# Three weighted neighbour rows summed ahead of the attention product of a sparse graph layer

## What was changed

The first three places of a tile are summed by weight ahead of the product, in `SUM`: ScalarE writes place 0 times its weight, VectorE adds place 1 and then place 2. TensorE turns `SUM` into `bZ` with a matmul in transpose mode against the identity, and adds places 3 and 4 and the chunk to it as before. The diagonals of the first three places are no longer made, and those of places 3 and 4 move from VectorE to ScalarE. Some semaphores are merged.

```diff
-        DG = sb("DG", [P, 2, CH, P])
+        DG = sb("DG", [P, 2, CH - SUMMED, P])
+        SUM = sb("SUM", [P, 2, D])
...
# VectorE
-            def diagonal(t, k):
-                if k == ADIAG:
-                    expd.wait(v, t)
-                    if t >= 2:
-                        zt_ps.wait(v, t - 2)
-                diag.by(V.tensor_scalar(DG[:, t % 2, k, :], ident[:], EX[:, t % 2, k:k + 1], None, ALU.mult))
+            def add_second(t):
+                sum_a.wait(v, t)
+                sum_b.by(V.scalar_tensor_tensor(SUM[:, t % 2, :], HJ[:, t % SLOTS, 1, :], EX[:, t % 2, 1:2], SUM[:, t % 2, :], ALU.mult, ALU.add))
+
+            def add_third(t):
+                sum_b.wait(v, t)
+                diag.by(V.scalar_tensor_tensor(SUM[:, t % 2, :], HJ[:, t % SLOTS, 2, :], EX[:, t % 2, 2:3], SUM[:, t % 2, :], ALU.mult, ALU.add))
...
             def weighted_matrix(t):
                 wedge.wait(v, t)
-                diag.by(V.tensor_scalar(DG[:, t % 2, KD, :], RT[:, t % RING, :], WE[:, t % 2:t % 2 + 1], None, ALU.mult))
+                if t >= 2:
+                    zt_ps.wait(v, t - 2)
+                diag.by(V.tensor_scalar(DG[:, t % 2, KD - SUMMED, :], RT[:, t % RING, :], WE[:, t % 2:t % 2 + 1], None, ALU.mult))
...
-                for k in range(ADIAG, KD):
-                    if c:
-                        diagonal(i - 3, k)
+                if c:
+                    add_second(i - 3)
                 for t in late(i)[2:3]:
                     keep_ht(t)
                 if f:
                     rest(i + LEAD)
+                if c:
+                    add_third(i - 3)
                 if z:
                     attended(i - 5)
...
# ScalarE
+            def first_weighted(t):
+                expd.wait(a, t)
+                if t >= 2:
+                    zt_ps.wait(a, t - 2)
+                sum_a.by(S_.activation(SUM[:, t % 2, :], HJ[:, t % SLOTS, 0, :], ACT.Relu, scale=EX[:, t % 2, 0:1]))
+
             def diagonal(t, k):
-                if k == 0:
-                    expd.wait(a, t)
-                    if t >= 2:
-                        zt_ps.wait(a, t - 2)
-                diag_a.by(S_.activation(DG[:, t % 2, k, :], ident[:], ACT.Relu, scale=EX[:, t % 2, k:k + 1]))
+                diag_a.by(S_.activation(DG[:, t % 2, k - SUMMED, :], ident[:], ACT.Relu, scale=EX[:, t % 2, k:k + 1]))
...
                     exponent(i - 3)
-                    for k in range(ADIAG):
+                    first_weighted(i - 3)
+                    for k in range(SUMMED, KD):
                         diagonal(i - 3, k)
...
# TensorE
                 for d in range(KC):
-                    for c in range(CH):
-                        mm = MM(bZ[:, d * P:(d + 1) * P], HJ[:, t % SLOTS, c, d * P:(d + 1) * P], DG[:, t % 2, c, :], start=c == 0, stop=c == CH - 1)
+                    MM(bZ[:, d * P:(d + 1) * P], SUM[:, t % 2, d * P:(d + 1) * P], ident[:], start=True, stop=False, is_transpose=True)
+                    for c in range(SUMMED, CH):
+                        mm = MM(bZ[:, d * P:(d + 1) * P], HJ[:, t % SLOTS, c, d * P:(d + 1) * P], DG[:, t % 2, c - SUMMED, :], start=False, stop=c == CH - 1)
                 zt_ps.by(mm)
```

More of the change, by code:

```diff
@@ L66 @@
 ABUF = 3
-ADIAG = 3
+SUMMED = 3
 OFTEN = 3
@@ L245, in edge_path @@
         in_a = [sem(f"adj_in{i}") for i in range(ABUF)]
-        c_pool, c_dve, c_low, c_hj = sem("pool_constants"), sem("dve_constants"), sem("window_starts"), sem("ring_zeroed")
-        c_pow = sem("powers_made")
+        c_pool, c_dve, c_hj = sem("pool_constants"), sem("dve_constants"), sem("ring_zeroed")
         zero_in = sem("zero_rows_stored")
@@ L264, in edge_path @@
         inv, rscale = sig("row_inverse"), sig("row_scale")
-        wt_ps, wedge, diag, diag_a = sig("weights_at_edges"), sig("edge_weight"), sig("diagonals", CH - ADIAG), sig("diagonals_of_act", ADIAG)
+        wt_ps, wedge, diag, diag_a = sig("weights_at_edges"), sig("edge_weight"), sig("sums_and_edge_matrix", 2), sig("diagonals", KD - SUMMED)
+        sum_a, sum_b = sig("first_weighted"), sig("second_added")
         zt_ps, zt_sb, o_ps, x1, stat1, aggr1 = (sig(n) for n in ("z_product", "z_kept", "o_product", "x1", "stats1", "means1"))
@@ L269, in edge_path @@
         p_dve = Signal(sem("stream_placed"), 19)
-        p_ps = sem("stream_prefix")
+        p_ps = sem("stream_prefix_then_flag")
         lst2 = sig("chunk_list_steps", 4)
@@ L278, in edge_path @@
         gsoon = sem("soon_gathered")
-        end_d, end_p = sem("flag_dve"), sem("flag_turned")
+        end_d = sem("flag_dve")
         ysum, yd, turned1, y_ps, y_sb, o1_ps, o1_sb, o_add = (sig(n) for n in ("direct_summed", "y_summed", "y_turned", "y_product", "y_kept", "o1_product", "o1_kept", "o1_added"))
@@ L394, in _ @@
                 ins = V.memset(low2[:, t:t + 1], float(LOW2[t] * P))
-            ins.then_inc(c_low, 1)
+            ins.then_inc(c_dve, 1)
             V.memset(SR[:, :, L:], NOWHERE).then_inc(c_dve, 1)
@@ L622, in _ @@
                         ins = V.tensor_scalar(POW[:, k, :], ident[:], float(BLK << k), None, ALU.mult)
-                    ins.then_inc(c_pow, 1)
+                    ins.then_inc(edge_prod, 1)
             roots0(NGRP - 1)
@@ L719, in stream_b @@
                 step(15)
-                v.wait_ge(c_low, 1)
+                v.wait_ge(c_dve, 4)
                 p_dve.by(V.tensor_tensor(BASE2, RS2, low2[:], ALU.subtract))
@@ L778, in flag_all @@
             def flag_all():
-                v.wait_ge(end_p, 1)
+                v.wait_ge(p_ps, 2)
                 V.reduce_max(zs[0:1, 7:8], FROW, AX.X).then_inc(end_d, 1)
@@ L1052, in _ @@
             MM = nc.tensor.matmul
-            pe.wait_ge(c_dve, 7)
+            pe.wait_ge(c_dve, 8)
             pe.wait_ge(in_e, 16)
@@ L1063, in _ @@
             mm.then_inc(edge_prod, 1)
-            pe.wait_ge(edge_prod, 4)
+            pe.wait_ge(edge_prod, 5)
             pe.wait_ge(in_n, 32)
-            pe.wait_ge(c_pow, 1)
             def turn0(t):
@@ L1222, in _ @@
                     pe.wait_ge(end_d, 7)
-                    MM(FROW, zs[:, 6:7], ident[:], start=True, stop=True).then_inc(end_p, 1)
+                    MM(FROW, zs[:, 6:7], ident[:], start=True, stop=True).then_inc(p_ps, 1)
             def gathered_sum(t):
```

## The program it belongs to

```python
h = relu(layernorm(x))
node_att = softmax(h @ node_w, axis=0)
hh = h @ edge_w
e = where(adj > 0, hh @ hh.T, NEG_BIG)
edge_att = softmax(e, axis=1)
x = x + (adj * (node_att * edge_att)) @ (h @ weight) + bias
h = relu(layernorm(x))
x = x + relu(norm_adj @ h @ W)          # norm_adj = (adj + I), scaled by degree on both sides
```

## Baseline

| | before |
|---|---|
| median time | 523.71 us (3 runs, 522.25 to 527.53) |
| profiled execution, own time | 526.29 us |
| profiled execution, span | 524.5 us |
| TensorE matmul busy in the span | 410.5 us (78%) |
| VectorE busy | 418.9 us (80%) |
| ScalarE busy | 297.2 us (57%) |
| GpSimd busy | 337.0 us (64%) |
| z product (L1151), matmuls | 768 of 278 ns |
| ScalarE diagonals (L948) | 96 of 391 ns |
| VectorE waits for ScalarE's `DIST` before L496, 60 to 300 us | 6.5 us in 15 times |

### Profiler output for the unedited kernel

How to read it: one execution, slowest core, us unless ns; L and a number is a source line. 1 busy time by engine, 2 the same in 40 slices (tenths; PEclk the granted TensorE clock), 3 DMA queues, 4 the chain that set the end, 5 groups by cost and what they waited for, 6 DMA issues and landing times.

```text
span 524.5 us, 9640 instructions
## 1 busy us (share of the span) xinstructions
PE 410.5 (78%) x2520; PEld 328.2 (63%) x2520; DVE 418.9 (80%) x2199; ACT 297.2 (57%) x563; POOL 337.0 (64%) x340
## 2 busy tenths in 40 slices
PE   3159788989999998999998887624787877677684
PEld 2137466878788877898887877612465555445453
DVE  6969797999989989999997989753877888566532
ACT  8794778658777797787897654360233333232111
POOL 1007477467776776777776770677777777777770
PEclk9568897999999999999998999875989999897888
DMA  7999999698899987998996222263344443444432
GB/s 243 406 376 401 410 374 345 222 332 289 331 321 363 332 310 290 332 369 319 338 349 198 68 68 98 87 189 104 109 127 132 128 140 110 128 118 122 130 121 63
DMA packets 38652, 121.82 MB, mean 232 GB/s; under 512 B 7328, under 2 KB 25283, under 8 KB 34500
## 3 DMA queue, kind: packets, MB, share of 16 engines
q1 hardware_dynamic: 18644, 80.75, 41.0%
q0 software_dynamic: 15792, 36.23, 22.4%
q10 hardware_dynamic: 4160, 4.19, 2.5%
HBM read 115.47 MB, written 12.58 MB: 244 GB/s over the span
## 4 chain that ended last, share of the span: by engine, by line
DVE 24%; issue 20%; PE 16%; ACT 15%; DMA 14%; POOL 10%; ACTq 0%; POOLq 0%; SPq 0%; DVEq 0%
DMA HJ<-h_rows,A 7%; ACT junk L912 7%; POOL HJ L384 5%; DMA HJ<-h_rows,NBR 4%; PE z L1151 3%; POOL A L367 3%; PE code L1093 3%; ACT DG L948 2%; PE by_row L1083 2%; DVE st L408 2%; ACT G L973 2%; PE g_rows L1232 1%; DVE prod L525 1%; POOL HJ L378 1%; POOL A L378 1%
## 5 line engine op out<-in xcount | busy, mean ns | idle before, releaser
L349 POOL DMA_INDIRECT HJ<-h_rows,NBR x192 | 194.4, 1012 | 117.1 <-issue 45.5
L912 ACT ACTIVATE junk<-A 128x2048 bf16<-128x2048 f32 x64 | 121.8, 1903 | 1.0
L1151 PEld LDWEIGHTS z<-DG,HJ 128*128 128x128 f32 x768 | 92.9, 195 | 1.9
L1151 PE MATMUL z<-DG,HJ 128*128 128x128 f32 x768 | 92.7, 278 | 0.0
L384 POOL DMA_INDIRECT HJ<-h_rows,A x73 | 74.5, 1021 | 22.3 <-issue 17.4
L1232 PE MATMUL g_rows<-HJ,A 128*128 128x256 f32 x128 | 44.7, 455 | 32.4 <-DMA HJ<-h_rows,A 32.2
L1093 PE MATMUL code<-A,POW 128*128 128x256 bf16 x512 | 69.6, 292 | 0.0
L525 DVE CUSTOM_DVE_ANT_0 prod<-G,HJ 128x256 f32<-128x256 f32 x160 | 64.1, 419 | 1.2 <-DMA HJ<-h_rows,NBR 0.8
L1093 PEld LDWEIGHTS code<-A,POW 128*128 128x128 bf16 x512 | 49.2, 101 | 14.9 <-issue 0.9
L1232 PEld LDWEIGHTS g_rows<-HJ,A 128*128 128x128 f32 x128 | 22.0, 204 | 48.0 <-DMA HJ<-h_rows,A 38.2
L1232 PE MATMUL lists<-HJ,A 128*128 128x256 f32 x128 | 39.9, 437 | 10.4 <-DMA HJ<-h_rows,A 10.2
(11 more groups left out here) (199 smaller groups left out, 926.5 us busy)
## 6 DMA issues: line engine op xcount, KB each, us to landing
A<-in_adj_dram SPq DMA_DIRECT2D x32, 2048.0 KB
X<-in_x_dram SPq DMA_DIRECT2D x4, 1024.0 KB, 11.5
h_rows<-G SPq DMA_DIRECT2D x4, 1024.0 KB, 8.7
out_dram<-junk SPq DMA_DIRECT2D x32, 128.0 KB, 2.0
HJ<-h_rows,NBR POOLq DMA_INDIRECT x224, 2.8
h_rows<-G ACTq DMA_DIRECT2D x2, 1408.0 KB, 6.0
HJ<-h_rows,A POOLq DMA_INDIRECT x73, 2.8
h_rows<-G ACTq DMA_DIRECT2D x1, 1024.0 KB, 5.5
```

The costliest lines, as they stand in the source:

```text
L349: g.indirect_dma_start(out=HJ[:, t % SLOTS, c, :], out_offset=None, in_=table0, in_offset=bass.IndirectOffsetOnAxis(ap=NBR[:, t, c:c + 1], ...
L912: checked.by(S_.activation(junk[:], A[:, t % ABUF, j * (N // 2):(j + 1) * (N // 2)], ACT.Square, accum_out=SQ[:, t, j:j + 1]))
L1151: mm = MM(bZ[:, d * P:(d + 1) * P], HJ[:, t % SLOTS, c, d * P:(d + 1) * P], DG[:, t % 2, c, :], start=c == 0, stop=c == CH - 1)
```

## Expected

The prediction took VectorE to set the pace in the main loop. It summed 523.7 + 10.4 (new sums) - 3 (absorbed in gaps) - 0.5 (last tile) = 530.6 us, with a range of 524.5 to 536 us.

## Measured

The edit cost 2.7% of the run time.

| | before | after |
|---|---|---|
| median time | 525.9 us (10 runs, 522.25 to 531.91) | 540.57 us (10 runs, 536.61 to 542.29) |
| ratio | | 1.027, 95% interval 1.023 to 1.031 |
| profiled execution's span | 524.5 us | 539.5 us |
| granted TensorE clock, whole span | 0.915 | 0.874 |
| TensorE matmul busy | 410.5 us | 400.9 us |

The change makes the kernel 2.7% slower. VectorE has 11 us more work, about what the rows before promised, TensorE's instructions fell from 2520 to 2200, and the time grew by more than VectorE's work.

A forecast was written before the change was run, and what follows sets the result against it.

The forecast's parts named there:

- The term for VectorE's sums: Main loop: two sums at 0.78 us replace two diagonals at 0.42, adding 0.36 us a tile, 10.4 us over 29 tiles.
- TensorE's 1 us for each tile: z product on TensorE: falls from 2.84 to about 1.8 us; in the full loop this only lengthens TensorE's wait.
- 3 were to be absorbed by VectorE's idle time: Main loop: of VectorE's 6.5 us waiting for ScalarE's `DIST`, 3 us would absorb part of the new sums.
- A gain of 0.5 us: Last tile into the second layer: about 1 us from shorter z, against the serial sums, leaves some 0.5 us.
- The strongest way to the other side: Main loop: TensorE's saving reaches lists and scores VectorE waits for, giving about 516 us; faster by over 1% had chance 0.10.

## Afterwards

### Why the prediction was wrong

**The cause.** Most of the loss came from TensorE's granted clock. In the main loop VectorE is the busiest engine and sets the length of a round, and the change took 10 of 24 instructions of z for each tile from TensorE. TensorE then stood still for about 2.2 us in a long round, 1.91 us until VectorE's edge weight `WE` was ready and 0.26 us until `R`, the matrix for the next lists, was; before, these two waits came to 0.6 to 1.0 us. Its granted clock went from 1.00 to 0.88 from 100 to 260 us. The codes, the 16 matmuls that pack the adjacency rows for VectorE, took 3.59 us where the clock was down at 0.50, in place of 1.99. And VectorE waited 13.0 us for them where it had waited 4.2.

With z shortened in the kernel before and nothing else changed, the time was 530.9 us instead of 525.7. With VectorE's new work but z at its old length it was 530.7, against 540.6 for the whole change. With the whole change and ten useless matmul instructions for each tile on TensorE it was 533.7, against 538.7 for the change on the same chip. Between tiles 3 and 23 the change took 11.3 us longer in one profile and 7.1 in another than with the useless instructions, and VectorE's wait for the codes there was 10.9 and 7.2 us, where it was none with them. Each half of the change cost about 5 us alone and the two together 14.7; the intervals of the halves (0.4 to 2.1% and 0.4 to 1.7%) are too wide to tell whether the halves simply add up.

**The direction was right, the size wasn't.** The prediction said 530.6 us, with 536 as its upper end; the time was 540.6. The term for VectorE's sums alone made the forecast slower, and the larger part of the loss was not in it.

**The step that failed.** The prediction said of TensorE's 1 us for each tile that in the full loop it "only lengthens TensorE's wait" and counted it as nothing. TensorE's wait did lengthen, but that isn't nothing: over 20 tiles of the full loop, the change took 177.9 and 173.7 us in its two profiles, and 166.6 us with the useless instructions added on TensorE. So the term that was set to 0 is a loss of 7 to 11 us over those tiles. The trace of before held a warning: from 110 to 160 us TensorE was busy for 45.95 of 50 us at a clock of 1.00, and from 340 us on, where it was busy for 128.5 of 184 us, the clock was 0.88.

**VectorE's sums.** Predicted was 0.36 us more for a tile, from two diagonals at 0.42 us together and two sums at 0.39 us each. The new sums held the engine for 0.40 and 0.38 us, and VectorE was busy for 430.0 us in place of 418.9, so the price was right. Of the 10.4 us for 29 tiles 3 were to be absorbed by VectorE's idle time. It was more: between tiles 3 and 23, with the useless instructions keeping the clock at 0.99, VectorE was busy for 6.7 us more, and the stretch grew by 3.4 us. With z at its old length the sums came to 5.0 us in the kernel's time, where the prediction had 10.4 - 3 = 7.4; by the interval it could be 2 to 9.

**The end of the loop.** A gain of 0.5 us was expected from the last tile on, where the shorter z leads to the second layer. From the last tile's row maximum to the end the change took 193.8 and 192.6 us in its two profiles, against 193.3 before, so no gain can be told. The eight tiles ahead of it took 62.8 and 62.9 us, against 61.7 before.

**The strongest way to the other side** was that TensorE's saving would reach VectorE through lists and scores and bring 516 us. It did not come about: with the saving alone the kernel was 5.2 us slower, not faster.

**The same pattern elsewhere.** The Trainium skill, "TensorE: Matmul & The Clock Gate", section "HAM oscillation — how this bites in real kernels", tells of a matmul kernel in which TensorE waits for data after each tile, loses its clock and starts each next tile at the lower one. This case's trace has the same pattern, with VectorE in the place of the transfer; the idle stretches ahead of the fall at 229.7 us were 1.91 us and then 0.26 us, with one short product between them.

**The transposes.** The change also replaced part of z by two matmuls in transpose mode. The same page of the Trainium skill says in "Part 4: PE-mode transpose" that transpose mode doesn't count as busy for the clock in the same way. No run here shows it by itself. The transposes alone don't bring the loss: with both kept and ten instructions added, the clock was 0.99 from 100 to 260 us, and without transposes, with z of 24 instructions, it was 0.98.

### What to carry to other kernels

Taking work off an engine with slack can cost time when that engine is TensorE: look at the granted clock of the stretch, and ask what clock the trace shows where the engine is less busy. If TensorE does something later in the same round that the bottleneck engine reads, price that work at the lower clock as well, here 3.59 us in place of 1.99 for the codes. The busy share hides it, since a slower clock fills the time with fewer instructions: from 110 to 160 us TensorE ran 22% fewer of them and was only 9% less busy, at a clock of 0.91 in place of 1.00.

### What the runs showed of the hardware

- Two idle stretches of 1.91 and 0.26 us on TensorE, with one short product between them, were followed by the clock at 0.50. The length of the waits isn't enough to tell whether it falls: with the shortened z alone in the kernel before, waits of 1.51 us and then 0.56 us stood ahead of a fall at 225 us, and waits of 1.51 and 0.57 us at 207 to 209 us were followed by none, with the clock at 1.00 from 205 to 222 us.
- With the idle time moved within the round, from one wait of 21.0 us in total to another of 20.6 us, the clock from 100 to 260 us was 0.87 against 0.88.
- Ten matmul instructions for each tile that nobody reads, 1.28 us a tile, went with a clock in the loop of 0.99 in place of 0.91 on the same chip, and the stretch from tile 3 to tile 23 was 7.1 us shorter.
